# Fourier layers of a fused network: two modes per product, block-diagonal channel mixing, a projection with few weight columns, transfers of whole rows from two queues

### Which function is being tuned?

```python
def fourier_layer(x, fw_i):
    x_ft = jnp.fft.rfft2(x, s=(M, N), norm='ortho')
    lo = jnp.einsum('bixy,ioxy->boxy', x_ft[:, :, :M1, :M2], w_lo)   # M1 = M2 = 12
    hi = jnp.einsum('bixy,ioxy->boxy', x_ft[:, :, -M1:, :M2], w_hi)
    ...
    return jnp.fft.irfft2(out_ft, s=(M, N), norm='ortho')
h = conv1x1(concat(x, grid), p_w, p_b)          # 3 -> 32 channels
for i in range(4):
    x1 = fourier_layer(h, fw[i])
    x1 = jax.nn.relu(conv1x1(x1, w1_w[i], w1_b[i]))
    h = h + conv1x1(x1, w2_w[i], w2_b[i])
h = jax.nn.relu(conv1x1(h, q1_w, q1_b))         # 32 -> 4
h = conv1x1(h, q2_w, q2_b)                      # 4 -> 1
```

### Which lines change?

It does five things. `modes`: the low and the high modes of kx sit in two halves of the partitions, so that one product of 128 rows and 32 moving columns does two modes; zeros in `lhs` keep the halves apart. There are 144 products a layer in place of 288. `mix1`: w1 is laid out block-diagonally for four modes of ky (128x128), and 24 products of 128 rows and 128 moving columns replace 96 of 32 rows and 32 columns; the inverse along x then has 128 rows, 80 of them zero. The projection: the weights are now `proj` (32 columns, half of them zero) and the transposed data moves, 128 columns at a time, in four column groups. `gather`: 8 transfers each from SyncE's and ScalarE's queue, each with one run of 2304 bytes per partition where there were two of 1152. Beginning and end: the first products wait for three constants only, loads are split over two queues, GpSimd zeroes four tiles, and the last two 1x1 convolutions are one ScalarE pass and one product per bank.

```diff
+    bx = padded(bx.reshape(2, MODES_X // 2, 2, 128).transpose(1, 0, 2, 3).reshape(48, 128))
...
-    a["f_modes"] = fw.transpose(0, 6, 2, 5, 1, 4, 3).reshape(LAYERS, 64, 288 * CH)
+    a["f_modes"] = fw.transpose(0, 1, 6, 2, 5, 4, 3).reshape(LAYERS, 128, 144 * CH)
     w1, w2 = np.asarray(i["L0_tok_w1_w"]), np.asarray(i["L0_tok_w2_w"])
-    a["f_w1t"] = np.tile(w1.transpose(0, 2, 1), (1, 4, 1))
+    w1t = np.zeros((LAYERS, 4, CH, 4, CH), f32)
     w2n = np.zeros((LAYERS, 4, CH, 4, CH), f32)
     w2t = np.zeros((LAYERS, 4, CH, 4, CH), f32)
     q1 = np.zeros((4, CH, 4, MID), f32)
     for b in range(4):
+        w1t[:, b, :, b, :] = w1.transpose(0, 2, 1)
         w2n[:, b, :, b, :] = w2
         w2t[:, b, :, b, :] = w2.transpose(0, 2, 1)
         q1[b, :, b, :] = np.asarray(i["L0_tok_q1_w"]).T
+    a["f_w1t"] = w1t.reshape(LAYERS, 128, 128)
...
-    steps = [("proj", 1), ("modes", 3), ("mix1", 12), ("inv_x", 6), ("turn_y", 8), ("inv_y", 16), ("turn_r", 16),
+    steps = [("proj", 1), ("modes", 3), ("mix1", 6), ("inv_x", 6), ("turn_y", 8), ("inv_y", 16), ("turn_r", 16),
              ("fwd_y", 8), ("turn_x", 6), ("fwd_x", 4), ("mix2", 4)]
     first, owners = {}, []
     for name, n in steps:
         first[name] = len(owners)
-        owners += ["v"] * n if name in ("mix2", "proj") else ["va"[k % 2] for k in range(n)]
+        owners += ["v"] * n if name in ("mix2", "proj") else list("vvaava") if name == "mix1" else ["va"[k % 2] for k in range(n)]
     return first, owners
...
+        def gather(eng, l, kh):
+
+            eng.wait_ge(s_spec, l + 1)
+            for part in range(2):
+                rows = 64 * kh + 32 * part
+                for b4 in range(4):
+                    eng.dma_start(lhs[rows:rows + 32, kh, b4, :, :, :].rearrange("p c g m -> p (c g m)"),
+                                  spec[32 * b4:32 * b4 + 32, kh, 1 - part:3 - part, :, :].rearrange("p c g m -> p (c g m)")).then_inc(s_lhs, 16)
...
-            def gather(l):
-
-                sp.wait_ge(s_spec, l + 1)
-                for c2, plane in ((0, (0, 1)), (1, (2, 0))):
-                    for c in range(2):
-                        for b4 in range(4):
-                            sp.dma_start(lhs[32 * c2:32 * c2 + 32, c, :, :].rearrange("p (g b) m -> p g b m", g=2)[:, :, b4, :],
-                                         spec[32 * b4:32 * b4 + 32, plane[c], :, :]).then_inc(s_lhs, 16)
-
-            gather(0)
+
+            sp.wait_ge(s_zero, 4)
+            gather(sp, 0, 0)
             with sp.Fori(1, LAYERS) as l:
-                gather(l)
-            for g in range(2):
-                for b4 in range(4):
-                    if g == 0 and b4 == 0:
-                        sp.wait_ge(s_fin, 6)
-                    sp.dma_start(h_spatial[4 * g + b4].rearrange("(a r) y -> a (r y)", r=2),
-                                 tok[32 * b4:32 * b4 + 32, g, :]).then_inc(s_tok, 16)
+                gather(sp, l, 0)
...
+            for n, t in enumerate((q0, proj, lhs, v_in)):
+                if n:
+                    pool.wait_ge(s_zero, n)
+                nc.gpsimd.memset(t[:], 0.0).then_inc(s_zero, 1)
...
             for _, src in mine("proj", 1):
-                move(proj[:], src[:, 0:16]).then_inc(done, 1)
+                for par in range(2):
+                    i = move(proj[:, par, 16 * par:16 * par + 16], src[:, 0:16])
+                i.then_inc(done, 1)
             for r, src in mine("modes", 3):
-                move(y_out[:, r].rearrange("p k c b -> p (k c b)"), src[:, 0:384]).then_inc(done, 1)
-            for ky, src in mine("mix1", 12):
-                i = move(v_in[0:48, ky, :], src[0:48, 0:256])
-                if ky:
+                new = src[:, 0:384].rearrange("p (x b c g) -> p x b c g", x=MODES_X, b=4, c=2)
+                for c in range(2):
+                    i = move(y_out[:, r, :, c, :, :].rearrange("p x g b -> p x b g"), new[:, :, :, c, :])
+                i.then_inc(done, 1)
+            for k, src in mine("mix1", 6):
+                r, g = divmod(k, 2)
+                i = move(v_in[0:48, 4 * r:4 * r + 4, 128 * g:128 * g + 128].rearrange("p q (b c) -> p b q c", b=4),
+                         src[0:48, :].rearrange("p (b q c) -> p b q c", b=4, q=4))
+                if r:
                     i.then_inc(done, 1)
                     continue
 
                 i.then_inc(s_b1, 1)
-                eng.wait_ge(s_b1, l + 1)
-                nc.vector.scalar_tensor_tensor(out=v_in[0:1, 0, :], in0=b1c[:, :], scalar=float(S), in1=v_in[0:1, 0, :],
+                eng.wait_ge(s_b1, l * 2 + (g + 1))
+                at = slice(128 * g, 128 * g + 128)
+                nc.vector.scalar_tensor_tensor(out=v_in[0:1, 0, at], in0=b1c[:, at], scalar=float(S), in1=v_in[0:1, 0, at],
                                                op0=ALU.mult, op1=ALU.add).then_inc(done, 1)
...
-            layers(act, lambda l, last: empty_banks(act, l, "a", last))
+            act.dma_start(lift[:], d["f_lift"].rearrange("p (s n) -> p s n", s=2)).then_inc(s_const, 16)
+            act.dma_start(img_row[:], d["f_img_row"].rearrange("p (s n) -> p s n", s=32)).then_inc(s_const, 16)
+            act.dma_start(w2n[:], d["f_w2n"].rearrange("l p n -> p l n")).then_inc(s_const, 16)
+            act.dma_start(w1t[:], d["f_w1t"].rearrange("l p n -> p l n")).then_inc(s_const, 16)
+            act.dma_start(b1[:], d["f_b1"].rearrange("l p n -> p l n")).then_inc(s_const, 16)
+            act.dma_start(by[:], d["c_by"].rearrange("p (s n) -> p s n", s=2)).then_inc(s_const, 16)
+            act.dma_start(w2t[:], d["f_w2t"].rearrange("l p n -> p l n")).then_inc(s_const, 16)
+            act.wait_ge(s_zero, 4)
+            gather(act, 0, 1)
+
+            def layer(l, last):
+                empty_banks(act, l, "a", last)
+                if not last:
+                    gather(act, l + 1, 1)
+
+            layers(act, layer)
+            act.wait_ge(s_layer, LAYERS)
+            for h in range(2):
+                nc.scalar.activation(hid[:, h, :], mid[:, h, :], ACT.Relu, bias=q1b[:, 0:1], scale=1.0).then_inc(s_hid, 1)
...
-            for xh in range(32):
-                mm(mid[:, xh // 16, 32 * (xh % 16):32 * (xh % 16) + 32], img_row[:, xh, :], q0[:].rearrange("p g n -> p (g n)"),
-                   start=(xh % 16 == 0), stop=False, skip_group_check=True)
+            for h in range(2):
+                for par in range(2):
+                    for j in range(4):
+                        x0 = 16 * h + 2 * par + j // 2
+                        mm(mid[32 * j:32 * j + 32, h, :], q0[:, j % 2, par, :], img_row[:, x0:x0 + 13:4, :], start=(par == 0), stop=False,
+                           tile_position=(0, 32 * j), skip_group_check=True)
...
+                both = lhs[:].rearrange("p k b c g m -> p (k b c g) m")
                 for r in range(3):
                     out = fill("modes", r)
-                    for kx in range(MODES_X):
+                    for kx in range(MODES_X // 2):
                         for q in range(4):
-                            m = (4 * r + q) * MODES_X + kx
-                            i = mm(out[32 * q:32 * q + 32, 16 * kx:16 * kx + 16], w_modes[:, m, :], lhs[:, :, :, m],
+                            m = (4 * r + q) * (MODES_X // 2) + kx
+                            i = mm(out[32 * q:32 * q + 32, 32 * kx:32 * kx + 32], w_modes[:, m, :], both[:, :, m],
                                    start=True, stop=True, tile_position=(0, 32 * q))
                     i.then_inc(s_full, 1)
 
-                for ky in range(12):
-                    r, q = divmod(ky, 4)
-                    if q == 0:
+                for k in range(6):
+                    r, g = divmod(k, 2)
+                    if g == 0:
                         emptied(pe, l, FIRST["modes"] + r)
-                    out = fill("mix1", ky)
-                    for b in range(B):
-                        i = mm(out[0:48, 32 * b:32 * b + 32], y_out[32 * q:32 * q + 32, r, :, :, b].rearrange("p k c -> p (k c)"),
-                               w1c[32 * q:32 * q + 32, :], start=True, stop=True, tile_position=(32 * q, 0))
+                    out = fill("mix1", k)
+                    for b4 in range(4):
+                        i = mm(out[0:48, 128 * b4:128 * b4 + 128], y_out[:, r, :, :, g, b4].rearrange("p x c -> p (x c)"), w1c[:], start=True, stop=True)
                     i.then_inc(s_full, 1)
 
-                step_in_sbuf(pe, l, "mix1", 12)
+                step_in_sbuf(pe, l, "mix1", 6)
                 for k in range(6):
                     out = fill("inv_x", k)
                     for j in range(4):
                         g, ky = divmod(4 * k + j, 12)
-                        i = mm(out[:, 128 * j:128 * j + 128], v_in[0:48, ky, 128 * g:128 * g + 128], bx[:], start=True, stop=True)
+                        i = mm(out[:, 128 * j:128 * j + 128], v_in[:, ky, 128 * g:128 * g + 128], bx[:], start=True, stop=True)
                     i.then_inc(s_full, 1)
...
```

(69 more changed lines are left out.)

27 lines of the change are left out of this document (11 added, 16 removed).

### What did one profiled run look like?

The page is one execution under the profiler, slowest core; times in us unless marked ns, Lnnn a source line. Parts: engine busy times, 40 slices in busy tenths (PEclk is TensorE's granted clock), DMA queues, the critical chain, the costliest instruction groups (busy, mean ns, idle before and its releaser), DMA issues. The chain is left out here.

```text
span 7217.0 us, 220832 instructions
## 1 busy us (share of the span) xinstructions
PE 6721.5 (93%) x90632; PEld 4662.6 (65%) x90632; DVE 5678.7 (79%) x7593; ACT 5131.6 (71%) x4280; POOL 351.6 (5%) x381
## 2 busy tenths in 40 slices
PE   8786999999999999999999999999999688799978
PEld 7785666666666666666666666666666466455555
DVE  1125999999999999999999999999999444555555
ACT  1114998899899899989989998998999222444431
POOL 0001111100100000000000000000000000000000
PEclk6667999999999999999999999999999555899988
DMA  2101111011011011101101110110111000000000
GB/s 41 28 21 33 37 41 32 29 40 40 26 36 42 27 34 41 39 24 37 42 25 35 42 35 27 38 41 25 37 40 32 4 0 0 16 14 27 27 31 7
DMA packets 113139, 215.30 MB, mean 30 GB/s; under 512 B 20785, under 2 KB 36940, under 8 KB 111887
## 3 DMA queue, kind: packets, MB, share of 16 engines
q1 hardware_dynamic: 111834, 191.62, 8.8%
q0 software_dynamic: 320, 9.44, 0.6%
HBM read 174.94 MB, written 21.36 MB: 27 GB/s over the span
## 5 line engine op out<-in xcount | busy, mean ns | idle before, releaser
L1324 PE MATMUL l_score<-l_unit,l_sel 128*32 128x288 f32 x67584 | 4299.9, 408 | 63.2 <-DVE l_unit L1040 38.6
L1171 ACT ACTIVATE l_unit<-l_q,l_xdup 128x2304 f32<-128x2304 f32 x1920 | 4118.8, 2209 | 114.0 <-PE l_score L1324 77.4
L1324 PEld LDWEIGHTS l_score<-l_unit,l_sel 128*32 128x32 f32 x67584 | 2803.6, 109 | 1411.2 <-issue 338.5
L1040 DVE TENSOR_SCALAR l_unit<-l_q,l_xdup 128x2304 f32<-128x2304 f32 x2304 | 3232.5, 1411 | 63.0 <-PE l_score L1324 60.5
L1082 DVE SCALAR_TENSOR_TENSOR l_wide_acc<-l_row,l_minus_k,l_wide_acc 128x576 f32<-128x576 f32 x1512 | 1219.3, 809 | 0.0
L1961 DVE TENSOR_REDUCE mq_mx<-mq_wide 128x1 f32<-128x576 f32 (+1 forms) x320 | 240.4, 751 | 251.3 <-PE mq_wide L2130 251.1
L904 POOL TENSOR_TENSOR l_vbs<-l_vb,l_bvb 128x64 f32<-128x64 f32 x288 | 214.7, 746 | 3652.0 <-PE l_score L1348 3514.3
L1195 ACT ACTIVATE l_e<-l_e,l_vb 128x576 f32<-128x576 f32 x288 | 223.0, 774 | 180.9 <-DVE l_e L1093 164.5
L2053 ACT ACTIVATE mq_p<-mq_wide,mq_nmx 128x576 f32<-128x576 f32 (+1 forms) x320 | 233.7, 735 | 143.2 <-DVE mq_nmx L1963 141.1
L1203 ACT COPY l_at<-l_turn 128x512 f32<-128x512 f32 x288 | 166.5, 578 | 159.4 <-PE l_score L1348 138.4
L2043 ACT COPY mq_pt<-mq_turned 128x512 f32<-128x512 f32 (+1 forms) x160 | 86.8, 542 | 234.2 <-PE mq_turned L2144 234.2
(11 more groups left out here) (339 smaller groups left out, 4955.1 us busy)
## 6 DMA issues: line engine op xcount, KB each, us to landing
l_row<-q_scratch SPq DMA_DIRECT2D x512, 288.0 KB
q_scratch<-l_signed_q SPq DMA_DIRECT2D x72, 144.0 KB, 4.1
fno_w_modes<-in_f_modes POOLq DMA_DIRECT2D x4, 2304.0 KB, 15.3
mq_cr<-ctx_scratch SPq DMA_DIRECT2D x8, 1152.0 KB, 5.3
ctx_scratch<-mq_c_out SPq DMA_DIRECT2D x8, 1024.0 KB, 4.3
fno_lhs<-fno_spec SPq DMA_DIRECT2D x64, 72.0 KB, 2.0
ctx_scratch<-mq_c_out SPq DMA_DIRECT2D x8, 128.0 KB, 4.2
out_dram<-res SPq DMA_DIRECT2D x4, 256.0 KB, 3.7
```

The source lines that it names most:

```text
L1040: nc.vector.tensor_scalar(unit[:, (KEYS * p + g) % RING, :, :].rearrange("p a t -> p (a t)"), q[:].rearrange("p a t -> p (a t)"), xdup[:, ...
L1171: nc.scalar.activation(unit[:, (KEYS * p + g) % RING, :, :].rearrange("p a t -> p (a t)"), q[:].rearrange("p a t -> p (a t)"), ACT.Relu, b ...
L1324: last = mm(score[32 * j:32 * j + 32, 2 * (p % 3) + half, 0:288], sel[:, j, 15 - g:47 - g], unit[:, (KEYS * p + g) % RING, j, 288 * half:2 ...
```

### How fast was the old version?

| what | us |
|---|---|
| time, median of 3 runs (lowest to highest) | 7201.31 (7198.47 to 7211.75) |
| profiled execution, its own time | 7218.7 |
| its span | 7217.0 |
| busy time of TensorE in the span | 6721.5 |
| Fourier layer 0, start of its products to start of the next layer's | 48.4 to 203.6 |
| Fourier layers 1 and 2 | 155.10 each |

### What did the forecast say?

The change was taken to act only in the first 591 us, a serial chain on TensorE with transfers between layers. Savings of 26 + 22 + 84 + 12 + 20 + 18 + 11 + 3 = 196 gave 7005 us, range 6950 to 7060.

### What happened to the run time?

Run time went down by 2.6%.

The changed kernel takes 7027.25 us (median of four runs, 7026.46 to 7027.90) against 7206.53 us (7198.47 to 7236.95) beside it: a ratio of 0.9735, with a 95% interval of 0.9712 to 0.9758. The profiled execution of the changed kernel has a span of 7025.0 us, that of the kernel before 7217.0. Their difference of 192 us lies wholly in the Fourier part: up to the first product behind it (`n_turned`) 620.51 us went by before and 428.84 after, 191.7 us less, and from there to the end 6596.5 and 6596.2.

What follows compares the result with a forecast made beforehand.

Steps and rivals of the forecast that it cites:

- Mode products: Fourier part, 288 products a layer taking about 14.5 us: half the instructions give 8, saving 6.5 a layer, 26 us in all.
- Mixing with w1: Channel mixing, 14.5 us a layer at half clock: 48 records of 128 moving columns take 9, saving 22 us in all.
- Projection step: Transposes with projection, 34 us a layer: 32 weight columns loaded, 128 moving, clock holds; 13 us, saving 84 in four layers.
- a layer repeats every 155.1 us: Premise for the Fourier part: every layer has the same length, 155.1 us.
- Forward transform: Step behind the projection: the clock would hold into it, saving 4 us in each of three layers, 12 us.
- Inverse along x and its transposes: 17.8 us almost all at half clock; with 128 rows instead of 48 the clock may rise, 5 a layer, 20 us.
- Transfers: Gather between layers: 11.9 us without work become 6 with two queues and longer runs, 18 us for three.
- Start: Input's projection shrinks from 12.3 us to under 2, transfers beside it remain; with the earlier start 11 us saved.
- Tail: End of the Fourier part: a saving of 3 us.
- "about 140" us for a low clock: Case for the whole change: if the clock stays low everywhere, about 140 us of the saving remain.
- strongest way to slower: Column-group products run serially, 0.21 us a record; mixing, evictions gain nothing; gathers delayed 10 us each: 7230 us; slower 0.02.

### Why was the prediction right, and where it was not?

The main cause of the measured 179 us is twofold. About 85 of the 192 us between the two profiles are TensorE's granted clock, which stands at 1.00 (2.4 GHz) from the mixing with w1 to the end of the projection where it was 0.50 (1.2 GHz) for most of these steps; the rest is less work and less issue. The number that shows the first: with only 112 zero columns added to the moving operand of the old projection, and its work otherwise unchanged, the projection step went from 34.1, 29.4, 20.8 and 29.6 us to 21.5 in every layer, and the kernel became 40 us shorter in the profile and 49 by the medians. With the old projection put back into the changed kernel it lost 75 us, of which about 45 are the clock, in the step itself (33) and in the forward transform behind it (12).

The 85 us are a sum, for the execution of the kernel before that was profiled (its runs on three occasions went from 7198 to 7249 us, so in another execution the share differs): 28 in the projection step (113.8 us in four layers before, 85.8 with the zero columns), 11 in the forward transform behind it, 27 in the inverse along x and its transposes, whose instruction counts did not change, and about 19 in the mixing, an estimate from 48 records of 0.213 us at half clock, which with the gap behind them would have been 10.9 us in place of 6.2. The remainder of 107 us is 35 for the mode products, 27 for the projection's own products, some 14 for the mixing, 15 for the transfers and the mixing with w2, and 13 at the start; the last 3 are in the transposes and the forward transform along x, whose instructions did not change.

Point by point, forecast against the two timelines:

- Mode products, 26 us by halving their number: 35.0. Right cause (with the products split again, two where there was one, the four steps took 54.7 us in place of 23.2), a little undersized: 5.8 us a layer where 8 were taken.
- Mixing with w1 in a quarter of the products, 22 us: 32.7. A length between half and full clock was taken, 9 us a layer; it took 6.2, as the clock was at 1.00 from the first record, having risen within the step of the mode products ahead.
- Projection step with the data moving in column groups, 84 us: 54.7. This is the step that failed. It multiplied layer 0's 34 us by four, when the same step had taken 29.4, 20.8 and 29.6 in the others, which is 23 of the 29 us missed; the sentence "a layer repeats every 155.1 us" was wrong, as the layers took 155.1, 150.5 and 139.5. And 13 us were expected where 14.8 were measured: a bank takes 0.94 us, not 0.7. The records themselves came at 0.044 us each, within the 0.03 to 0.06 foreseen. In each bank the weight loads pause 0.17 us ahead of the products in column groups and 0.20 behind them, where the old shape had no such pause.
- Forward transform, 12 us because the clock would hold into it: 11.0, and the run with zero columns alone gave the same 11.
- Inverse along x and its transposes, 20 us, a guess at the effect of 128 rows: 27.2. With 48 rows in place of 128 in the changed kernel, 19 of them were lost again, so the rows matter as was argued; the other 8, by subtraction, come from entering the step at full clock.
- Transfers, 18 us: 14.4 (11.9 to 7.1 us, three times). Both the queues and the longer runs were credited; issuing everything from one queue, with the longer runs kept, gave 11.7 us, so nearly all of it is the second queue.
- Start, 11 us: 13.4. The size is near, but one part of it was mispriced: the projection of the input was to shrink from 12.3 us to under 2, and it kept TensorE busy for 7.08 of the 8.50 us of its stretch, at a clock of 0.50, since its 16 products still move 512 columns each. It cost little, as the first products waited for the transfers 1.4 us longer; and the first TensorE work began 8.9 us earlier, at 12.9 in place of 21.9 us.
- Tail, 3 us: none. From the last projection to the load of the tokens it was 15.9 us and is 16.5: what the shorter arithmetic gained, the eight stores in small pieces took (5.4 us to issue, 3.6 before).

The terms sum to 196 and the timelines differ by 192, because the oversized projection made up for the undersized mixing, mode products and inverse transform; that the total came so near is luck. The forecast time, 7005 us, is 22 us below the measured 7027, and 17 of these have another reason: the 196 us were read from a profiled execution of 7218.7 us and then subtracted from a median of 7201.3. From its own time the sum would have given 7023. Nor do the "about 140" us for a low clock follow from the terms given: with the mixing at 10.2 us a layer and the projection at 22, both at half clock, the sum is 26 + 17 + 48 + 18 + 11 + 3 = 123, which would have been 7078 us, outside the stated range. So the range held because the clock rose.

The strongest way to slower, with products in column groups running one after another at 0.21 us a record, did not come: eight records take 0.35 us from their first start to the start of the transposes behind them, 0.044 each; the zero columns in the old projection, 128 columns moving and no column groups, needed 0.89 us for eight, 0.11 each.

The Trainium skill bears on the clock and on the projection. Its page "TensorE: Matmul & The Clock Gate", section "What's actually happening", names the two levels of the clock and says that it depends on how busy TensorE has recently been; section "HAM oscillation — how this bites in real kernels" of the same page explains a fall by idle gaps. The levels agree with the trace; a fall through idle gaps does not describe this case, as the clock fell from 1.00 to 0.50 in the projection step with TensorE busy for 6.10 of 6.10 us ahead of the fall and 28.00 of 28.00 behind it. Here the measurement decides: the busy time as the trace counts it was full with 16 columns moving and with 128, and only with 128 did the clock stay. The same page of the Trainium skill, section "LDWEIGHTS (loading the stationary operand)", says of a weight load that "it's the 128 columns that matter" and not the rows. The traces agree: at full clock the loads of 128 columns took 0.11 us each both with 48 rows (16 in 1.70 us, with the inverse along x on 48 rows) and with 128 (49 in 5.43 us), and the loads of 32 columns in the changed projection 0.02 (eight in 0.16 us). The old projection's eight records of 16 moving columns took 0.81 us at full clock, 0.10 each, hardly less than the 0.11 with 128 moving. The Trainium skill's page "TensorEngine Tiling (Array Packing)", section "Key Properties", says that changing the tiling mode drains the engine; the pauses of 0.17 and 0.20 us around each group agree with that, though no run parts this cause from others. Section "When to Use Tiling" of the same page of the Trainium skill advises, for small right-hand sides, to swap the operands and use column groups, as the changed projection does: its own products, clock apart, gave 27 us.

### What carries over to other kernels?

Read the granted clock of each step before you price it. A step that shows TensorE busy all the time at 0.50 can be worth a good part of its length without any work removed: here 34.1 us became 21.5 with zero columns added, and 9.4 us were 6.6 with zero rows. Try more moving columns or more rows, with zeros if need be, and look at the steps ahead too, since a step starts at the clock that the one before left: the mixing ran at 1.00 from its first record.

A step that repeats should be read in every repetition, and a gain read from a profiled execution should be subtracted from that execution's own time.

Sixteen transfers on one queue, at 0.6 us of issue each, are a cost by themselves; a second queue that is idle took 4.6 of the 11.7 us away.

### What was not expected of the hardware?

The spread of the kernel before goes with the clock. Its runs beside these experiments went from 7201 us at a mean clock of 0.924 to 7249 us at 0.917, and the projection step took between 20.8 and 34.1 us with the same instructions in one execution. The changed kernel's runs lie between 7026 and 7034 us at 0.938 or 0.939.

The pace of the mode products hardly depends on the clock. In layer 0 of the changed kernel the clock rose in the pause between two groups of them, in a stretch without TensorE work:

```profile
35.62:38.70 3.08, 3.08 (x204) 3.04 (x203) 1.14 (x4) 0.04 (x1) 0.00 (x0) 0.50 0.03 5
39.70:40.36 0.66, 0.00 (x0) 0.00 (x0) 0.00 (x0) 0.00 (x0) 0.00 (x0) 1.00 0.00 0
40.36:41.74 1.38, 1.38 (x86) 1.29 (x86) 0.00 (x0) 0.00 (x0) 0.00 (x0) 1.00 0.05 12
```

The 203 records at half clock took 3.18 us and the 85 at full clock 1.45, 0.016 and 0.017 us each. With the products split in two of 16 columns, 128 records did take less at full clock, 1.42 us in place of 1.95, but the pause behind them grew by as much, and the next group started 3.46 us after them at either clock. So the rise within that step brought it nothing, and only helped the steps behind it.

Products of 48 rows took the clock from 1.00 down to a mean of 0.62 over their own 9.4 us, with 128 columns moving and TensorE busy for 8.44 of them. Other numbers of rows were not tried in this step; the inverse along y, with 96 rows and 256 columns moving, ran at 1.00 right behind, where the transposes ahead of it had been at a mean of 0.69.
